# Turning the normalized rows of chunks 3 to 7 through HBM and VectorE, where TensorE turned them

### What does this kernel compute?

```python
# x, ctx: (4, 512, 512) fp32; H = 16 heads of HD = 32
def attn(q, k, v):                       # attention among the 16 heads of one token
    Q = (q @ Wq.T + bq).reshape(bs, sl, H, HD)
    K = (k @ Wk.T + bk).reshape(bs, sl, H, HD)
    V = (v @ Wv.T + bv).reshape(bs, sl, H, HD)
    weight = softmax(einsum('bshd,bsgd->bshg', Q, K), axis=-1)
    return einsum('bshg,bsgd->bshd', weight, V).reshape(bs, sl, nf) @ Wo.T + bo
def ffn(x):
    return einsum('bsi,oi->bso', x, weight * scale_weight[:, None]) + bias
x = x + tanh(g_xattn) * attn(layernorm(x), ctx, ctx)
x = x + tanh(g_ffn) * ffn(layernorm(x))
```

### What does the change do?

For chunks 3 to 7 the layernorm writes x1 into a spare buffer with its columns reordered (`x_quads`); SyncE stores that to a scratch in HBM and loads it back so that each 32-partition block holds one quarter of the columns; VectorE's 32x32 block transpose then writes `x1_t`, from which ScalarE and VectorE make the two parts. The transpose stands between the two halves of the softmax in VectorE's queue. TensorE turns x1 for chunks 0 to 2 only. The next load of x into `x_norm` then waits for the layernorm's last write in place of the turn.

```diff
+            def save_x(c):
+                sp.wait_ge(n_done[0], TILES * (c + 1))
+                sp.sem_inc(sp_passed, 1)
+                sp.dma_start(x_scratch.rearrange("(t p) n -> p t n", p=P),
+                             x_quads.rearrange("p (t n) -> p t n", t=TILES)).then_inc(x_saved, DMA)
+
+            def load_x_quads(c):
+                sp.wait_ge(x_saved, DMA * (c + 1 - FIRST_BOUNCED))
+                sp.sem_inc(sp_passed, 1)
+                for q in range(QH):
+                    sp.dma_start(x_quads[HD * q:HD * (q + 1)].rearrange("p (a x) -> p a x", x=P),
+                                 x_scratch.rearrange("(a s) (q x) -> q s a x", s=HD, q=QH)[q]
+                                 ).then_inc(x_moved, DMA)
...
                     load_k(i + 1)
                     load_q(i + 1)
+                if exists(i + 2):
+                    save_x(i + 2)
                 if exists(i + 1):
                     save_v(i + 1)
+                if exists(i + 2):
+                    load_x_quads(i + 2)
                 if exists(i - 1) and not late_f(i - 1):
                     save_y(i - 1)
...
-                if exists(i + 2):
-                    turn_x1(i + 2, x2_read(i - 1) if exists(i - 1) else x1_read(i + 1))
+                if first(i):
+                    turn_x1(i + 2, x1_read(i + 1))
...
+            def x1_apply(c):
+                if by_pe(c):
+                    return norm_apply(0, x_norm, x_norm, c)
+                dve.wait_ge(n_rstd[0], TILES * (c + 1))
+                for t in range(TILES):
+                    nc.vector.tensor_scalar(
+                        x_quads[:, D * t:D * (t + 1)].rearrange("p (q k r) -> p k q r", q=QH, k=KC),
+                        x_norm[:, t, :].rearrange("p (k q r) -> p k q r", k=KC, q=QH), moments[0][:, t, 0:1],
+                        rstd[0][:, t:t + 1], ALU.subtract, ALU.mult).then_inc(n_done[0], 1)
+
+            def x1_turn(c):
+
+                dve.wait_ge(x_moved, DMA * QH * (c + 1 - FIRST_BOUNCED))
+                nc.vector.transpose(x1_t.rearrange("p k (a s) -> p a k s", s=HD),
+                                    x_quads.rearrange("p (a k r) -> p a k r", k=KC, r=HD)
+                                    ).then_inc(x1_turned, TILES)
...
                 softmax_a(i)
                 if final(i):
                     return last_softmax_step(i)
+                x1_turn(i + 1)
                 o_residual(i - 1, 0)
                 softmax_b(i)
                 o_residual(i - 1, 1)
-                turned_lo(xa_parts, x1_hi, x1_lo, i + 1)
+                turned_lo(xa_parts, x1_hi, x1_lo, i + 1, src=x1_source(i + 1))
```

More of the change, by code:

```diff
@@ L58 @@
 WARM = (12,)
+FIRST_BOUNCED = 3
 def reached(engine, semaphore, value):
@@ L126, in gated_attention_kernel @@
         spread_flat = spread[:].rearrange("p o h t -> p (o h t)")
+        x_quads = raw_spare[:, :TILES * D]
+        x1_t = raw_spare[:, TILES * D:].rearrange("p (k n) -> p k n", k=KC)
         w_raw = [w.rearrange("p (k n) -> p k n", k=KC) for w in (
@@ L145, in gated_attention_kernel @@
         v_saved, v_in = sem("v_saved"), sem("v_in")
+        x_saved, x_moved = sem("x_saved"), sem("x_moved")
         y_saved = [sem(f"y_saved{t}") for t in range(TILES)]
@@ L179, in gated_attention_kernel @@
         k_scratch = nc.dram_tensor("k_scratch", (P, KC * TOK), F32, kind="Internal").ap()
+        x_scratch = nc.dram_tensor("x_scratch", (TOK, D), F32, kind="Internal").ap()
         x_rows = x.rearrange("b s d -> (b s) d")
@@ L249, in late_f, with by_pe, turned_by_pe, x1_source @@
             return isinstance(c, int) and c == CHUNKS - 3
+        def by_pe(c):
+            return isinstance(c, int) and c < FIRST_BOUNCED
+        def turned_by_pe(t):
+            return turn_ps[t][:].rearrange("p (k n) -> p k n", k=KC)
+        def x1_source(c):
+            return turned_by_pe if by_pe(c) else lambda t: x1_t[:, :, P * t:P * (t + 1)]
         def at_parts(c):
@@ L281, in load_x @@
             def load_x(c):
-                reached(sp, x1_turned, TILES * c)
+                if by_pe(c - 1):
+                    reached(sp, x1_turned, TILES * c)
+                else:
+                    sp.wait_ge(n_done[0], TILES * c)
                 sp.sem_inc(sp_passed, 1)
@@ L638, in tensor_step @@
                 if exists(i - 1):
-                    turn_x2(i - 1, x1_read(i + 1))
+                    turn_x2(i - 1, x1_read(i + 1) if first(i - 1) else x2_read(i - 2))
                     v_layer(i + 1)
@@ L663, in high, with turned_hi @@
                 return nc.scalar.activation(dst, src, ACT.Identity)
-            def turned_hi(parts, ready, done, c, free, tiles=range(TILES)):
+            def turned_hi(parts, ready, done, c, free, tiles=range(TILES), src=turned_by_pe):
                 for t in tiles:
@@ L668, in turned_hi @@
                     free(t)
-                    high(parts[:, HI, :, P * t:P * (t + 1)],
-                         turn_ps[t][:].rearrange("p (k n) -> p k n", k=KC)).then_inc(done, 1)
+                    high(parts[:, HI, :, P * t:P * (t + 1)], src(t)).then_inc(done, 1)
             def x1_high(c):
@@ L678, in free @@
                         reached(act, q_mm, 2 * c)
-                turned_hi(xa_parts, x1_turned, x1_hi, c, free)
+                turned_hi(xa_parts, x1_turned, x1_hi, c, free, src=x1_source(c))
             def x2_high(c, tiles=range(TILES)):
@@ L841, in low, with turned_lo @@
                 return nc.vector.tensor_tensor(dst, src, hi.bitcast(F32), ALU.subtract)
-            def turned_lo(parts, hi_done, done, c, tiles=range(TILES)):
+            def turned_lo(parts, hi_done, done, c, tiles=range(TILES), src=turned_by_pe):
                 for t in tiles:
@@ L846, in turned_lo @@
                     n = slice(P * t, P * (t + 1))
-                    low(parts[:, LO, :, n], turn_ps[t][:].rearrange("p (k n) -> p k n", k=KC),
-                        parts[:, HI, :, n]).then_inc(done, 1)
+                    low(parts[:, LO, :, n], src(t), parts[:, HI, :, n]).then_inc(done, 1)
             def row_stats(which, src, c, t):
@@ L1050, in second_step @@
                 w_low(WF, 0)
-                norm_apply(0, x_norm, x_norm, 3)
+                x1_apply(3)
                 w_low(WF, 1)
@@ L1081, in vector_step @@
                     norm_stats(0, x_norm, i + 2)
-                    norm_apply(0, x_norm, x_norm, i + 2)
+                    x1_apply(i + 2)
                 turned_lo(x2_parts, x2_hi, x2_lo, i - 1)
```

### What did one profiled run look like?

How to read it: one execution, slowest core, us unless ns; L and a number is a source line. 1 busy time by engine, 2 the same in 40 slices (tenths; PEclk the granted TensorE clock), 3 DMA queues, 4 the chain that set the end, 5 groups by cost and what they waited for, 6 DMA issues and landing times.

```text
span 289.4 us, 8697 instructions
## 1 busy us (share of the span) xinstructions
PE 274.0 (95%) x3556; PEld 241.2 (83%) x3556; DVE 191.2 (66%) x330; ACT 142.5 (49%) x272; POOL 85.7 (30%) x80
## 2 busy tenths in 40 slices
PE   7899997499999999999999999999999999699896
PEld 7779986487978998889988898889988898488675
DVE  2695369279885966388744975378753970498974
ACT  3656633862775327903494237813386236834500
POOL 4104000042255227032533218032443135004531
PEclk9999999899999999999999999999999999999999
DMA  6997779975773754576374755576284533662103
GB/s 203 365 356 202 215 244 235 234 170 127 276 198 98 165 198 152 140 158 204 137 165 140 143 211 163 127 147 214 89 203 118 107 145 118 177 110 77 69 4 111
DMA packets 65113, 48.60 MB, mean 168 GB/s; under 512 B 36288, under 2 KB 54464, under 8 KB 65088
## 3 DMA queue, kind: packets, MB, share of 16 engines
q1 hardware_dynamic: 64944, 47.73, 60.0%
q10 hardware_dynamic: 144, 0.52, 0.5%
HBM read 31.46 MB, written 16.78 MB: 167 GB/s over the span
## 4 chain that ended last, share of the span: by engine, by line
PE 73%; DMA 10%; SPq 6%; DVE 5%; ACT 3%; issue 2%; POOL 0%; DVEq 0%; ACTq 0%
PE acc L449 60%; PE turn_ps L483 4%; PE score_ps L568 4%; DMA late<-wv_t 3%; DMA q_pad<-q_scratch 3%; PE attn_ps L590 2%; PE score_ps L449 2%; DMA q_scratch<-q_t 2%; DMA v_scratch<-v_or_norm 2%; SPq L308 2%; SPq L323 1%; DVE late L978 1%; ACT late L738 1%; DVE v_or_norm L877 1%; SPq L333 1%
## 5 line engine op out<-in xcount | busy, mean ns | idle before, releaser
L449 PE MATMUL acc<-ctx_parts,wk_parts 128*128 128x256 f32 x384 | 48.7, 286 | 0.2
L449 PEld LDWEIGHTS acc<-ctx_parts,wk_parts 128*128 128x128 f32 x384 | 47.6, 194 | 1.2 <-ACT wk_parts L663 0.3
L738 ACT ACTIVATE late<-attn_ps 32x256 f32<-32x256 f32 x120 | 45.0, 375 | 6.6 <-PE attn_ps L590 3.8
L449 PE MATMUL acc<-wv_parts,ctx_parts 128*128 128x512 f32 x192 | 46.8, 399 | 1.1 <-ACT wv_parts L663 1.1
L1136 POOL TENSOR_TENSOR rstd<-var_eps,minus_half 128x1 f32<-128x1 f32 (+1 forms) x24 | 17.2, 718 | 99.7 <-DVE var_eps L866 99.7
L449 PE MATMUL acc<-xa_parts,wq_parts 128*128 128x256 f32 x384 | 46.4, 280 | 0.0
L449 PEld LDWEIGHTS acc<-xa_parts,wq_parts 128*128 128x128 f32 x384 | 45.6, 188 | 0.3
L449 PEld LDWEIGHTS acc<-wv_parts,ctx_parts 128*128 128x128 f32 x192 | 35.4, 188 | 9.1 <-issue 1.3
L449 PE MATMUL acc<-wo_parts,xa_parts 128*128 128x512 f32 x168 | 40.9, 400 | 1.0 <-ACT xa_parts L663 1.0
L449 PEld LDWEIGHTS acc<-wo_parts,xa_parts 128*128 128x128 f32 x168 | 31.1, 188 | 9.1 <-ACT xa_parts L663 1.5
L449 PE MATMUL acc<-wf_parts,x_parts 128*128 128x512 f32 (+1 forms) x132 | 30.5, 386 | 0.0
(11 more groups left out here) (81 smaller groups left out, 364.4 us busy)
## 6 DMA issues: line engine op xcount, KB each, us to landing
ctx_raw<-ctx_t SPq DMA_DIRECT2D x8, 512.0 KB, 5.1
x_norm<-x SPq DMA_DIRECT2D x8, 512.0 KB, 5.5
k_scratch<-k_t SPq DMA_DIRECT2D x8, 512.0 KB, 2.7
k_rows<-k_scratch SPq DMA_DIRECT2D x32, 128.0 KB, 3.6
q_pad<-q_scratch SPq DMA_DIRECT2D x32, 128.0 KB, 3.3
v_scratch<-v_or_norm SPq DMA_DIRECT2D x32, 128.0 KB, 2.2
v_keys<-v_scratch SPq DMA_DIRECT2D x16, 256.0 KB, 5.2
x_res<-x SPq DMA_DIRECT2D x8, 512.0 KB, 4.2
```

Source lines behind the costliest of these rows:

```text
L449: last = pe.matmul(dst, left(a, k), right(b, k), start=(n == 0), stop=(n == len(terms) - 1))
L738: nc.scalar.activation(attn_rows(t, q), attn_block(t, q), ACT.Identity).then_inc(a_out, 1)
```

### What were the times without the change?

| | before |
|---|---|
| median time | 292.8 us |
| profiled execution: its own time, its span | 291.16 us, 289.4 us |
| TensorE matmul busy | 274.0 us (95%), 3,556 instructions |
| VectorE busy | 191.2 us (66%), 330 instructions |
| ScalarE, GpSimd busy | 142.5 us (49%), 85.7 us (30%) |
| mean granted TensorE clock | 0.994 |
| DMA: share of 16 engines, mean rate | 60.0%, 168 GB/s |
| TensorE busy from 80 to 236 us, in five stretches | all of each stretch |
| last turn of x1 by TensorE begins | 222.1 us |

### What was predicted before the run?

TensorE was taken as the limit from 80 to 236 us. Five chunks at 1.04 us gave 5.2 us saved, less a few tenths for a possible wait: 288.0 us, 1.6% faster, range 286.3 to 291.5.

### Did it help?

New time over old: 0.9862, so faster.

The kernel after took 288.48 us, the median of 9 runs (285.51 to 291.57), against 292.46 us before: ratio 0.9862, 95% interval 0.9833 to 0.9891, or about 4 us faster. Disturbed executions are left out of the ratio. The prediction was 288.0 us.

The account below looks back on a forecast made before the run.

Parts of the forecast that it names:

- The size of the gain: On TensorE, eight transposes fewer a chunk, 1.04 us, for five chunks: 5.2 us saved, less a few tenths.
- a few tenths: Possible wait of the k layer's second half for the second residual to free its bank; none or some tenths of a us.
- The data came in time: Loads of x1 back from HBM land by 158.3 us, VectorE wants them at 159.5: some 1.2 us left.
- The strongest way to slower: Loads land 3 us late, k layer waits 2.7 us a chunk: 301 us; chance of over 2% slower 0.06.
- VectorE's delay: Block transpose of about 1.4 us ahead of the first residual pushes VectorE back by some 1.2 us.
- The room: Second residual ends near 165.9 us, k layer's second half needs its bank near 166.3: about 0.4 us left.

### Why was the prediction right?

**The main cause.** The kernel is about 4 us faster because TensorE, which was the limit from 80 to 236 us, no longer does five times eight transposes there, and the work that replaces them fits in beside it. With the eight transposes a chunk put back on TensorE with a result that nobody reads, and the store to HBM, the loads back and VectorE's block transpose all kept, the kernel took 292.42 us against 292.22 for the kernel before, ratio 1.0013 (0.9978 to 1.0047), and the distance between the q layers of two chunks went back from 32.17 to 33.04 us. With the transposes gone and nothing put in their place, that distance was 32.17 from chunk 4 on and the ratio 0.9866 (0.9821 to 0.991), the same as the change's 0.9862. So removal is the gain, and the added work lies beside the path. The prediction said just this: TensorE's queue is the limit there, and what leaves it shortens the kernel as long as no new wait takes its place.

**The size of the gain: a term too large.** The prediction took the busy row of the eight transposes, 1.04 us, five times, 5.2 us, and set off a few tenths. A turn is worth 0.88 us: the 33.05 us between two q layers before, less 32.17 after. The row's end is a modelled one and overlaps the next group. The score began 0.96 us after the turn's start, and without the turn 0.09 us comes back between the f layer and the score, which is 5.69 us in place of 5.60 from the f layer's start to the next group's. Five times 0.88 is 4.4 us, and the one long distance described below takes 0.5 of it; the five distances fell by 3.88 us in all. The forecast time, 288.0 us against 288.48, is closer than the forecast gain, and that is partly luck: the forecast took 4.8 us off a kernel before of 292.8 us, where 4.0 came off one that measured 292.46 over nine runs.

**The data came in time: right, with other sizes.** The prediction had the loads of the bounced x1 back at 158.3 us and 1.2 us to spare. The store took 4.3 us where 2.7 was assumed from the k store, but the loads had to wait for SyncE to issue the v store anyway (from 80 to 236 us SyncE stood for the x1 store once, for 0.2 us), and landed in 3.0 us, not 3.6: there by about 157, with VectorE coming for them at 158.92. The strongest way to slower, loads three us late, was far off. DMA share rose from 60.0% to 68.2%, and no wait on TensorE between 80 and 236 us has a DMA for its releaser.

**VectorE's delay: right that it fits, tighter than it looks.** The block transpose took 1.24 us where 1.4 was estimated, and pushed the two residuals back without holding up TensorE. They moved by 0.8 us where 1.2 was forecast: counted from the start of the o layer, the first began at 3.10 us before and 3.93 after, the second at 6.23 and 7.01. Before, the first stood 0.25 us for the o layer's result, and that idle time is now filled. The room, from the second residual's end until the k layer's second half needs its bank, was forecast as 0.4 us. With the block transpose done twice, VectorE came 1.35 us later and each chunk took 32.92 us, 0.75 more, so the room was 0.6 us. That kernel took 292.6 us, ratio 1.004 (0.9992 to 1.0088): another 1.35 us on VectorE undoes the whole change. What the prediction left out is that the first residual, not only the second, gates the k layer: in that run the k layer began when the first residual ended, and 0.45 of the 0.75 us were lost there.

**What the prediction didn't see.** One distance, between the q layers of chunks 3 and 4, was 32.67. There the o layer waited for the f residual on VectorE, which frees its bank. In the next chunk, before (line 984) and after (line 1035):

```profile
155.04 1.41 DVE L984 SCALAR_TENSOR_TENSOR late<-acc,tanh_g,late 128x512 f32<-128x512 f32 x2
157.68 5.87 PE L449 MATMUL acc<-wo_parts,xa_parts 128*128 128x512 f32 x24
...
154.56 1.40 DVE L1035 SCALAR_TENSOR_TENSOR late<-acc,tanh_g,late 128x512 f32<-128x512 f32 x2
156.15 5.87 PE L485 MATMUL acc<-wo_parts,xa_parts 128*128 128x512 f32 x24
```

Before, the first f residual began 2.64 us ahead of the o layer (155.04 to 157.68), after, 1.59 us (154.56 to 156.15 us), and it takes 0.7 itself: with the turn gone from between them, the room fell from 1.9 us to 0.9. Between the q layers of chunks 3 and 4 the k rows landed late: the slowest took 4.9 us from issue to landing, 3.8 in the next chunk, ScalarE stood 1.88 us for them where it stood 0.66, SyncE's issue of the q loads right behind took 2.66 us in place of 1.73, and the rest of ScalarE's and VectorE's chain came late with them. After, that stretch and the next:

```profile
112.41 2.66 SPq L326 DMA_DIRECT2D q_pad<-q_scratch  x4
116.52 2.10 ACT L761 ACTIVATE k_keys<-k_rows 128x1024 f32<-128x1024 f32 x1 [1.88 <-DMA k_rows<-k_scratch]
...
145.05 1.73 SPq L326 DMA_DIRECT2D q_pad<-q_scratch  x4
147.97 2.08 ACT L761 ACTIVATE k_keys<-k_rows 128x1024 f32<-128x1024 f32 x1 [0.66 <-DMA k_rows<-k_scratch]
```

It isn't the new traffic: with neither store nor loads the same chunk's distance was 32.57, with the same wait of TensorE, 1.79 us on ScalarE and 2.84 us of issue. One group of issues was slow at this point in the kernel before as well (2.86 us for the k rows, where chunks 4 to 6 took 2.10 to 2.18), and no wait of TensorE came of it; with the turns put back as dead work the distance was 33.04, with no wait either. But ScalarE stood only 1.08 and 0.86 us for the k rows in these two, so that the larger room would have taken in the whole delay is worked out here, not shown. Why the issues take longer in that chunk stays open. One sign is on record: in each of the five traces a packet of 0.02 MB on the instruction queue (q8) falls within the slow issue, after at 112.5 to 113 us, and from 120 to 200 us, where issues take their usual time, there is none. No run varied it, so that instruction loading is the cause is not shown.

**A price that was missed and cost nothing.** VectorE's busy time rose by 9.8 us, more than the five block transposes (6.2 us). The low parts of x1, which now read both operands from SBUF, add 4.7 (14.9 us against 10.2); the other groups are some 1.1 us shorter together. VectorE's groups by form, after (busy us, mean ns of one):

```profile
L876 DVE TENSOR_TENSOR xa_parts<-raw_spare,xa_parts 128x512 fp32r<-128x512 f32 x10 | 11.1, 1144 | 0.0
...
L876 DVE TENSOR_TENSOR xa_parts<-turn_ps,xa_parts 128x512 fp32r<-128x512 f32 x6 | 3.8, 678 | 0.8 <-ACT xa_parts L699 0.8
```

From `turn_ps`, in PSUM, one takes 678 ns; from SBUF the mean is 1,144, of which the first of each pair takes 1,541 to 1,632 and the second 678 to 682 (the section on the hardware shows the pair). With the bounce gone and the operands still in SBUF the mean was 1,144 too, so it isn't the DMA. The extra time came behind both residuals, and the q layer that needs it begins 1.4 us after it ends (163.79 + 2.23 = 166.02, against 167.45).

### What carries over to other kernels?

Price an instruction group that is taken off a pipelined engine by the starts around it, not by its busy row: here 1.04 us of row were worth 0.88. Taking work off the limiting engine also shortens the time that every other engine has for its own chain in between; look up each wait that such a stretch was hiding and how much room it leaves, for the bank that is freed first as for the one that is freed last. A distance between two equal marks, one a chunk, tells such kernels apart where total times scatter by more than the difference.

### What did the runs show of the hardware?

**VectorE beside GpSimd.** The two low parts of x1 took 1,623 and 678 ns in one chunk, in this order. The timeline after (lines 1212 and 876), and before with one operand in PSUM (lines 1160 and 841):

```profile
131.65 1.47 POOL L1212 TENSOR_TENSOR spread<-probs_t,same_token 128x768 f32<-128x768 f32 x1 [5.60 <-DVE probs_t L995]
132.04 2.22 DVE L876 TENSOR_TENSOR xa_parts<-raw_spare,xa_parts 128x512 fp32r<-128x512 f32 x2
...
164.15 1.47 POOL L1160 TENSOR_TENSOR spread<-probs_t,same_token 128x768 f32<-128x768 f32 x1 [6.24 <-DVE probs_t L944]
164.54 1.27 DVE L841 TENSOR_TENSOR xa_parts<-turn_ps,xa_parts 128x512 fp32r<-128x512 f32 x2
```

GpSimd's instruction ends at 133.12, and the first of the two, begun at 132.04, lasted to about 133.66; the second ran alone. Before, the same two with one operand in PSUM took 1.27 us together at 164.54, beside the same GpSimd instruction (164.15 to 165.62). The Trainium skill's page "SBUF — State Buffer", section "Who interferes with whom", says that a VectorE instruction with two SBUF inputs contends with a GpSimd instruction that reads SBUF, and one with a single SBUF input does not; the trace agrees with both halves: 1,623 ns with two SBUF inputs beside GpSimd, and 1.27 us for two, the pace of 678 each less their overlap, with one.

**Transposes on TensorE overlap.** One 128x128 fp32 transpose has a row of 273 ns, but eight in a row fill 1.04 us and are worth 0.88. The Trainium skill's page "TensorE: Matmul & The Clock Gate", Part 4, gives about 390 ns for one bf16 transpose alone and about 275 ns in one kernel; the fp32 row of 273 ns is near the latter, and eight times it would be 2.2 us, far from what eight cost here.
